# One exponential a row, two-pair copies of transposed P and products one row slot later in the long attention tiles

### What is the reference?

```python
scores = einsum('bhqd,bhkd->bhqk', q, k) * scale
mask = iq >= ik - WIN                    # causal, and 128 keys beyond; S = 4096
attn = softmax(where(mask, scores, -inf), axis=-1)
out = einsum('bhqk,bhkd->bhqd', attn, v)
```

### Which lines change?

In the long tiles (u < 32) the exponential of a row is one instruction over all its columns, where it had been 2048 columns and then the rest, with copies between them. "T", copy and "A" work on groups of two pairs: 4 transposes into one bank of PSUM, one copy of 128x512, products of both pairs. All copies of the long tiles are by ScalarE (every fourth had been VectorE's). The products with V of a group stand in the row slot after that of its transposes, where they had followed two pairs behind. The rest of slot and bank rules is kept. In the short tiles groups are single pairs as before. The accumulated sum of a row is now one number, so that VectorE's sum of the pieces before the reciprocal is gone for all tiles.

```diff
+U_GRP = [(U_PAIR[u] + 1) // 2 if u < 32 else U_PAIR[u] for u in range(NU)]
...
+def group_pairs(g):
+    u = GRP_UNIT[g]
+    j = g - GRP0[u]
+    return range(2 * j, min(2 * j + 2, U_PAIR[u])) if u < 32 else range(j, j + 1)
...
 def on_dve(g):
-    return g % 4 == 3
+    return g >= GRP0[32] and g % 4 == 3
...
-T_BANK = [(4, 5, 7)[g % 3] if g < PAIR0[32] else 4 + g % 2 for g in range(NPAIR)]
+T_BANK = [(4, 5, 7)[g % 3] if g < GRP0[32] else 4 + g % 2 for g in range(NGRP)]
...
-def pieces(n):
-    if n <= 17:
-        return [(0, 128 * n)]
-    return [(0, 2048), (2048, 128 * n)]
...
 for _s in range(NROW + 9):
...
+            a = U_GRP[u] * quarter // 4
+            b = U_GRP[u] * (quarter + 1) // 4
+            p = [("T", GRP0[u] + x) for x in range(a, b)]
+        if _s <= 133:
+            end = GRP0[u] + U_GRP[u] * quarter // 4
+            late = [("A", x) for x in range(_av, end)]
+            _av = end
     m = sorted([((i + 0.45) / len(q), e) for i, e in enumerate(q)]
                + [((i + 0.5) / len(p), e) for i, e in enumerate(p)]
+               + [((i + 1.3) / (len(late) + 0.3), e) for i, e in enumerate(late)]
...
-        if e[0] == "T" and e[1] >= 2:
-            row.append(("A", e[1] - 2))
+        if e[0] == "T" and GRP_UNIT[e[1]] >= 32:
+            row += [("A", x) for x in range(_av, e[1] - 1)] if _s > 133 else []
+            _av = max(_av, e[1] - 1) if _s > 133 else _av
...
 # ScalarE
-                ins = sc.activation(dst, src, AF.Exp,
-                                    bias=mneg[:, s % 4:s % 4 + 1], scale=-1.0,
-                                    accum_out=lp[:, u % 2, hh, x:x + 1])
+                sc.activation(dst, src, AF.Exp,
+                              bias=mneg[:, s % 4:s % 4 + 1], scale=-1.0,
+                              accum_out=lp[:, u % 2, hh:hh + 1]).then_inc(aE, 1)
...
-                if todo:
-                    exp_piece(s - 1, todo.pop(0))
+                    exp_row(s - 1)
...
-                    if seen == 2 and todo:
-                        exp_piece(s - 1, todo.pop(0))
...
-                    n = pair_rows(e)
-                    w = 256 if PAIR_UNIT[e] < 32 else 512
+                    n, w = group_box(e)
                     sc.activation(PTs[e % 4][:n, :w], pt(e)[:n, :w], AF.Copy).then_inc(aEv, 1)
...
 # VectorE
-                v.tensor_reduce(lsum[:, ul % 2, :], lp[:, ul % 2, :, :np_], AX.X,
-                                ALU.add).then_inc(vL, 1)
...
-                v.wait_ge(vL, u + 1)
-                v.reciprocal(rr[:, u % 2, :], lsum[:, u % 2, :]).then_inc(vRc, 1)
+                v.wait_ge(aE, 4 * u + 4)
+                v.reciprocal(rr[:, u % 2, :], lp[:, u % 2, :]).then_inc(vRc, 1)
```

More of the change, by code:

```diff
@@ L69 @@
     CH0.append(CH0[-1] + U_CH[_r // 4])
-PAIR0 = [0]
+U_GRP = [(U_PAIR[u] + 1) // 2 if u < 32 else U_PAIR[u] for u in range(NU)]
+GRP0 = [0]
 for _u in range(NU):
-    PAIR0.append(PAIR0[-1] + U_PAIR[_u])
-NPAIR = PAIR0[-1]
-PAIR_UNIT = [u for u in range(NU) for _ in range(U_PAIR[u])]
+    GRP0.append(GRP0[-1] + U_GRP[_u])
+NGRP = GRP0[-1]
+GRP_UNIT = [u for u in range(NU) for _ in range(U_GRP[u])]
+def group_pairs(g):
+    u = GRP_UNIT[g]
+    j = g - GRP0[u]
+    return range(2 * j, min(2 * j + 2, U_PAIR[u])) if u < 32 else range(j, j + 1)
 def on_dve(g):
-    return g % 4 == 3
-T_BANK = [(4, 5, 7)[g % 3] if g < PAIR0[32] else 4 + g % 2 for g in range(NPAIR)]
+    return g >= GRP0[32] and g % 4 == 3
+T_BANK = [(4, 5, 7)[g % 3] if g < GRP0[32] else 4 + g % 2 for g in range(NGRP)]
 T_PREV = [max([f for f in range(max(0, g - 4), g) if T_BANK[f] == T_BANK[g]], default=None)
-          for g in range(NPAIR)]
+          for g in range(NGRP)]
 DVE_EV, ACT_EV = [0], [0]
-for _g in range(NPAIR):
+for _g in range(NGRP):
     DVE_EV.append(DVE_EV[-1] + on_dve(_g))
@@ L120 @@
 PLAN = []
+_av = 0
 for _s in range(NROW + 9):
@@ L123 @@
     p = []
+    late = []
     if _s >= 5:
@@ L126 @@
         if u < NU:
-            a = U_PAIR[u] * quarter // 4
-            b = U_PAIR[u] * (quarter + 1) // 4
-            p = [("T", PAIR0[u] + x) for x in range(a, b)]
+            a = U_GRP[u] * quarter // 4
[5 more added lines that the diff above has]
+            _av = end
     m = sorted([((i + 0.45) / len(q), e) for i, e in enumerate(q)]
                + [((i + 0.5) / len(p), e) for i, e in enumerate(p)]
+               + [((i + 1.3) / (len(late) + 0.3), e) for i, e in enumerate(late)]
                + [((i + 0.6) / W_SLOT.count(_s), ("W", W_SLOT.index(_s) + i))
@@ L136 @@
         row.append(e)
-        if e[0] == "T" and e[1] >= 2:
-            row.append(("A", e[1] - 2))
+        if e[0] == "T" and GRP_UNIT[e[1]] >= 32:
+            row += [("A", x) for x in range(_av, e[1] - 1)] if _s > 133 else []
+            _av = max(_av, e[1] - 1) if _s > 133 else _av
     if _s == NROW + 8:
-        row += [("A", NPAIR - 2), ("A", NPAIR - 1)]
+        row += [("A", x) for x in range(_av, NGRP)]
     PLAN.append(row)
@@ L238, in build_program @@
     mneg = sb("mneg", 206.5625, [128, 4], F32)
-    lp = sb("lp", 207.75, [128, 2, 4, 3], F32)
-    lsum = sb("lsum", 206.6875, [128, 2, 4], F32)
+    lp = sb("lp", 207.75, [128, 2, 4], F32)
     rr = sb("rr", 206.75, [128, 2, 4], F32)
@@ L282, in build_program @@
     tQK, tT, tAV = sem("tQK"), sem("tT"), sem("tAV")
-    vS, vM, vL, vRc, vEv = sem("vS"), sem("vM"), sem("vL"), sem("vRc"), sem("vEv")
+    vS, vM, vRc, vEv = sem("vS"), sem("vM"), sem("vRc"), sem("vEv")
     aE, aEv = sem("aE"), sem("aEv")
@@ L365, in pt, with pair_rows, group_box @@
             return bank(T_BANK[g])
-        def pair_rows(g):
-            u = PAIR_UNIT[g]
-            return 64 * min(2, U_BLK[u] - 2 * (g - PAIR0[u]))
+        def pair_rows(u, j):
+            return 64 * min(2, U_BLK[u] - 2 * j)
+        def group_box(g):
+            u, js = GRP_UNIT[g], group_pairs(g)
+            return pair_rows(u, js[0]), (256 if u < 32 else 512) * len(js)
         @blk.tensor
@@ L446, in _ @@
                     elif kind == "T":
-                        u = PAIR_UNIT[e]
-                        if e == PAIR0[u]:
+                        u = GRP_UNIT[e]
+                        if e == GRP0[u]:
                             te.wait_ge(aE, 4 * u + 4)
@@ L455, in _ @@
                                 te.wait_ge(aEv, ACT_EV[f + 1])
-                        j, n = e - PAIR0[u], pair_rows(e)
                         if e == 0:
@@ L459, in _ @@
                         h0 = 2 if u < 32 else 0
[L460 to L465, removed]
+                        for j in group_pairs(e):
+                            n = pair_rows(u, j)
+                            for hh in range(h0, 4):
+                                c0 = 256 * (j - group_pairs(e)[0]) + 128 * (hh - h0)
+                                ins = te.transpose(
+                                    pt(e)[:n, c0:c0 + 128],
+                                    P_row(4 * u + hh).ap().bitcast(F32)[:, 128 * j:128 * j + n],
+                                    identf[:])
                         ins.then_inc(tT, 1)
@@ L488, in _ @@
                             te.wait_ge(aEv, ACT_EV[e + 1])
-                        if e == PAIR0[u] and u >= 1:
+                        if e == GRP0[u] and u >= 1:
                             te.wait_ge(aO, u)
-                        j, n = e - PAIR0[u], pair_rows(e)
+                        if u < 32 and e == GRP0[u]:
+                            te.wait_ge(dPT, 16 * (u + 1))
+                            te.wait_ge(dPT1, 16 * (u + 1))
                         g = u % 4
                         w = 256 if u < 32 else 512
-                        both = bf(PTs[e % 4][:n, :w]).rearrange("p (q t) -> p q t", t=2)
@@ L495, in _ @@
[L495 to L520, removed]
+                        for j in group_pairs(e):
+                            n = pair_rows(u, j)
+                            c0 = 256 * (j - group_pairs(e)[0])
+                            both = bf(PTs[e % 4][:n, c0:c0 + w]).rearrange(
+                                "p (q t) -> p q t", t=2)
+                            if u < 32 and j > 0:
+                                for jj in range(2 * j - 2, min(2 * j, U_PAIR[u])):
+                                    n1 = pair_rows(u, jj)
+                                    for t in range(2):
+                                        ins = te.matmul(
+                                            bank(6)[:, 128:256],
+                                            Vs[jj // 2][:n1, 2 * (jj % 2) + t,
+                                                        128 * g:128 * g + 128],
+                                            Td1[:n1, 2 * jj + t, :], start=False, stop=False)
+                                    if jj == U_PAIR[u] - 1:
+                                        ins.then_inc(tH1, 1)
+                            for t in range(2):
+                                val = Vs[j // 2][:n, 2 * (j % 2) + t, 128 * g:128 * g + 128]
+                                first = j == 0 and t == 0
```

(78 more changed lines are left out.)

### Where does the old version spend its time?

The page is one execution under the profiler, slowest core; times in us unless marked ns, Lnnn a source line. Parts: engine busy times, 40 slices in busy tenths (PEclk is TensorE's granted clock), DMA queues, the critical chain, the costliest instruction groups (busy, mean ns, idle before and its releaser), DMA issues.

```text
span 3539.8 us, 55306 instructions; the slowest of 8 cores (3524.0 to 3539.8 us)
## 1 busy us (share of the span) xinstructions
PE 3302.9 (93%) x18759; PEld 1777.2 (50%) x19096; DVE 2343.4 (66%) x4751; ACT 1122.3 (32%) x1736; POOL 120.0 (3%) x106
## 2 busy tenths in 40 slices
PE   6999988888888899889999999999999999999996
PEld 2776655666565555444444444444444444444442
DVE  2665679889888776557655556555576766655556
ACT  0000048889998766534100000000011111200103
POOL 0000000000012011100000000000000000000000
PEclk9999989999999999999999999999999999999998
DMA  9623236656767955688111111321222222211114
GB/s 164 122 60 69 51 74 112 113 116 119 121 121 114 147 107 106 121 226 276 57 39 39 39 39 37 73 76 60 63 98 85 84 102 84 75 51 39 60 39 166
DMA packets 378225, 331.51 MB, mean 94 GB/s; under 512 B 290656, under 2 KB 301024, under 8 KB 368096
## 3 DMA queue, kind: packets, MB, share of 16 engines
q1 hardware_dynamic: 370080, 290.21, 33.7%
q0 software_dynamic: 7872, 37.75, 6.9%
HBM read 238.13 MB, written 71.43 MB: 87 GB/s over the span
## 4 chain that ended last, share of the span: by engine, by line
PE 82%; issue 6%; DMA 4%; DVE 4%; ACT 3%; another core or an unknown queue 0%; SPq 0%; DVEq 0%; POOL 0%; ACTq 0%; POOLq 0%
PE ps L579 34%; PE ps L594 16%; PE ps L406 6%; PE ps L436 5%; PE ps L515 4%; PE ps L462 4%; PE ps L401 3%; PE ps L395 3%; PE ps L478 2%; DMA rd<-rr 2%; DVE Sbig L844 1%; PE ps L503 1%; DMA x2d<-r 1%; PE ps L518 1%; ACT PTs L674 1%
## 5 line engine op out<-in xcount | busy, mean ns | idle before, releaser
L579 PE MATMUL ps<-x2T,dec 128*128 128x512 bf16 x5519 | 1213.0, 380 | 11.5 <-DVE yst L1047 2.8
L579 PEld LDWEIGHTS ps<-x2T,dec 128*128 128x128 bf16 x5632 | 551.6, 98 | 672.2 <-issue 10.1
L594 PE MATMUL ps<-dec,hT 128*128 128x512 bf16 x2603 | 573.7, 379 | 11.7 <-DVE hT L1030 3.2
L844 DVE TENSOR_SCALAR_CACHE_REDUCE Sbig<-ps 128x1024 f32<-128x1024 f32 (+3 forms) x464 | 508.5, 1122 | 58.7 <-PE ps L436 25.7
L594 PEld LDWEIGHTS ps<-dec,hT 128*128 128x128 bf16 x2656 | 259.3, 98 | 326.1 <-issue 18.2
L900 DVE TENSOR_SCALAR dec<-X 128x512 uint16<-128x512 uint16 x792 | 183.5, 288 | 349.6 <-PE ps L594 214.2
L751 ACT ACTIVATE sil<-ps 128x512 f32<-128x512 f32 x176 | 95.7, 595 | 968.0 <-PE ps L579 961.8
L436 PE MATMUL ps<-K,Qt 128*128 128x512 bf16 (+3 forms) x1168 | 360.6, 369 | 35.1 <-DVE Sbig L844 23.8
L643 ACT ACTIVATE Pbig<-Sbig,mneg 128x2048 bf16<-128x2048 f32 x192 | 333.0, 1735 | 37.2 <-DVE mneg L869 35.6
L515 PE MATMUL ps<-PTs,V 128*128 128x256 bf16 (+3 forms) x1190 | 297.6, 310 | 47.5 <-ACT Oraw L663 32.2
L912 DVE TENSOR_TENSOR dec<-dec,X 128x2048 bf16<-128x2048 f16 x264 | 323.5, 1225 | 27.4
(11 more groups left out here) (107 smaller groups left out, 3005.8 us busy)
## 6 DMA issues: line engine op xcount, KB each, us to landing
X<-units_in SPq DMA_DIRECT2D x264, 256.0 KB, 2.7
Rsb<-rd SPq DMA_DIRECT2D x64, 256.0 KB, 5.8
xs<-x_in POOLq DMA_DIRECT2D x7, 2048.0 KB, 19.7
x2d<-r SPq DMA_DIRECT2D x12, 1024.0 KB, 9.8
wq<-wq_in POOLq DMA_DIRECT2D x4, 2048.0 KB, 84.3
qd<-Qst SPq DMA_DIRECT2D x64, 128.0 KB, 1.9
Qt<-qd SPq DMA_DIRECT2D x16, 512.0 KB, 7.3
ond<-Ost SPq DMA_DIRECT2D x16, 512.0 KB, 7.0
```

The source lines that it names most:

```text
L579: ins = te.matmul(bank(4 * (m % 2) + 2 * up + half), wt[:, n, 128 * b:128 * b + 128], x2T[:, 4 * n + b, 512 * half:512 * half + 512], star ...
L594: ins = te.matmul(bank(tt), hT[:, 11 * n + b, 128 * tt:128 * tt + 128], wt[:, n, :], start=(b == 0 and n == 0), stop=(b == 10 and n == 3))
L844: v.tensor_scalar(S_row(s)[:, 1024 * e:1024 * e + wid], sbuf2(n)[:, :wid], -SCALE, None, ALU.mult, ALU.min, accum_out=mm[:, s % 4, e:e + 1 ...
```

### What were the times without the change?

| | before |
|---|---|
| time, median of 3 runs | 3532.63 us |
| span of the profiled execution (core 6, the slowest of 8) | 3539.8 us |
| spans of all cores | 3524.0 to 3539.8 us |
| busy over the span: TensorE, VectorE, ScalarE | 3302.9, 2343.4, 1122.3 us |
| stretch of the long tiles, by the DMA transposes of head 1 | 499.0 to 1109.3 us |
| chain of work that ended last, by engine | PE 82%, issue 6%, DMA 4%, DVE 4%, ACT 3% |

### What was expected?

No engine alone bounded the long tiles before; TensorE would be busiest after, at 528 us and 90%, taking them from about 620 to 587 us. 3532.6 - 33 gives 3499 us, 8 times in 10 between 3468 and 3536.

### What happened to the run time?

The edit saved 1.3% of the run time.

| | before | after |
|---|---|---|
| time, median | 3532.63 us | 3486.15 us |
| ratio, 95% interval | | 0.9869 (0.9856 to 0.9882) |
| span of the profiled execution | 3539.8 us (core 6) | 3481.0 us (core 3) |
| long tiles: first to last issue of the transposing DMA of head 0, median of the cores | 610.8 us | 564.8 us |
| from there to the load that follows the attention loop, median of the cores | 412.1 us | 405.5 us |

The kernel is 46 us faster: 1.31%, by the interval 42 to 51 us. Stage lengths are read from one profiled execution of each kernel, and these two lie 58.8 us apart in span, so that the lengths add up to more than 46. The long tiles became 46.0 us shorter: 608.0 to 616.1 us over the eight cores before, 560.6 to 568.3 after. The short ones, with the handover between the two, became 6.6 us shorter, where the cores of one execution already differ by 13 us.

A forecast was written before the change was run, and what follows sets the result against it.

The forecast's parts named there:

- VectorE's relief of 50 us: Long tiles: VectorE loses 107 copies of 0.419 us, about 45 us, and 32 small sums, some 5 us: 50 us.
- ScalarE's relief of 48 us: Long tiles: 128 rows lose their second exponential piece, 57 us; copies go from 120 to 129 us; about 48 us relieved.
- how the stage was sized: Long tiles, about 620 us: TensorE, staying at 528 us, becomes busiest; at 90% the stage takes about 587 us.
- need not wait for the exponential: Long tiles: products with V read copies made a row earlier, sparing TensorE the exponential ahead of a copy; no size given.
- The named danger, the single buffer Td1: Long tiles: Td1's 6.9 us transfer starts a row later; losing 1 to 2 us a unit beyond gains gives 3545 us.

### Why was the prediction right, and where it was off?

**The main cause.** The gain needs two things together: the products with V one row slot later (the lag), and the work taken from VectorE and ScalarE. The lag takes TensorE out of ScalarE's order: its wait for ScalarE's copies fell from 50.1 to 8.6 us in 500 us of the long tiles. The lag alone, put into the kernel before (with its copy buffers cut in half, so that a slot's copies have room), made the long tiles 24.5 us shorter, of 53.2 us for the whole change on the same chip. Then less work of VectorE counts: useless operations that gave back 39 us of busy time, about the 41 us it had lost, made the long tiles of the kernel after 30.5 us longer. The parts do not simply add: with the lag undone and all the relief kept the kernel was 4.9% slower than before.

**Direction and place: right.** The prediction put the gain into the long tiles and left the rest untouched. They became 46.0 us shorter (610.8 to 564.8 us), where it had said 33. The short tiles and the handover to them became another 6.6 us shorter, which it had not counted and which is less than the 13 us by which the cores of one execution differ there. The time, 3486 us against the predicted 3499, lies inside the range of 3468 to 3536.

**VectorE's relief of 50 us: a fifth too large as work, right that it counts.** VectorE's busy time fell by 41 us (2343.4 to 2302.6). With every fourth copy given back to VectorE, 29 us of busy time, and ScalarE relieved of 22 us by that, the long tiles took 591.5 us (on another chip than the 564.8).

**ScalarE's relief of 48 us: about twice too large.** ScalarE's busy time fell by 25 us (1122.3 to 1097.2). The prediction added up durations: for the second exponential of a row 0.25 us of fixed cost and 0.194 for the read of the accumulator, 57 us in 128 rows, less 9 us for the larger copies. But ScalarE starts an instruction some 0.1 us before the one ahead of it ends, so that each one saved gives back less than it lasts. With the exponential split in two again its busy time rose by 31 us, 0.24 us a row; that leaves some 6 us as the price of the larger copies. The durations themselves are regular. The Trainium skill, ScalarE: Activation LUTs, section What ACT_TABLE_LOAD costs, gives 280 ns plus 0.833 ns a column for an ACTIVATE with a pointer bias. The trace agrees in the rows whose input is read in order, within 1% here: 3.396 us for 3712 columns, where an estimate by the page is 3.372. This term matters less than VectorE's: the 31 us of the split exponentials cost some 12 us of long tiles (577.0 us), on another chip than the kernel after, and with a ratio too uncertain for a verdict.

**The step that was off: how the stage was sized.** The prediction let TensorE become the busiest engine and kept its share at the 90% of before, which gave 587 us, 33 us less. ScalarE stayed the busiest, at 93% (467 of 500 us), with TensorE at 92% and VectorE at 90%. The 90% of before belonged to the order: TensorE stood behind copies that stood behind exponentials. The lag alone, with no work taken away, raised ScalarE's share from 89% to 93% (446 to 463 of 500 us). The prediction named this effect ("need not wait for the exponential") and gave it no time; alone it is worth about half. The two errors worked against each other. With ScalarE's true relief of 25 us the prediction's own sum would have had ScalarE at 535 us, the busiest, and at 90% a stage of some 594 us, 26 us less than its 620. That the forecast came within 13 us is in part luck.

**The named danger, the single buffer Td1: real, but small.** It said that a transfer started a row later should just be in time. In the kernel after ScalarE waited 10.1 us for it in 500 us, 7 times, on one core, and 4.5 to 18.4 us on others; in the kernel before its exponential waited for it 0.2 us at most. That is well under the 1 to 2 us a unit of the danger. It took back a part of the gain and did not decide. The rows were somewhat shorter than the 5 to 6 us it counted with, 4.9 us on average before and 4.6 after. What a second Td1 would give was not tried.

**Not settled.** ScalarE's part is known only from the exponentials, undone on another chip than the kernel after; the two-pair copies were never undone alone. Nor was the lag run with VectorE's relief alone, so the 28.7 us that the rest of the change adds to the lag are not divided between the engines. In the kernel without the lag, long exponentials, two-pair copies and a lower mean granted clock of TensorE (0.90 to 0.94 in the stretch, against 0.99) came together; which of them makes it slower than the kernel before was not separated.

### What carries over to other kernels?

When the engines of one loop are each at 85 to 90% and none is full, look for an operation that one in-order engine must finish before another may go on, and try its consumer a full round later. Here the work taken away came back as time with that, and with the lag undone the same relief came with a loss. A long operation is cheap where nobody waits for what stands behind it, and costly where somebody does: merged exponentials and larger copies came with a gain of 1.3% with the lag and a loss of 4.9% without. Size the gain with the new order's waits, not with the busy share of the old order. Price removed work by busy time, from start to start of instructions that follow each other, and not by adding up their durations.

### What did the runs show of the hardware?

- Instructions of ScalarE that follow each other without a wait overlap: a read of the accumulator lasts 0.19 us, and the copy behind it starts after 0.09; a copy of 128x256 lasts 0.36 us, and the next starts after 0.26. Splitting 128 exponentials in two added 256 instructions and 31 us of busy time.
- An exponential that reads its input at every second column lasts longer than one that reads it in order: 2.13 to 2.19 against 1.99 to 2.04 us for 2048 columns (kernel before), 4.00 to 4.09 against 3.71 to 3.77 us for 4096 (kernel after). Heads 0 and 1 are the ones read in that way.
- A minimum over 640 fp32 columns in SBUF took VectorE 0.815 us, as long as scaling 640 scores out of PSUM with their minimum (0.819 us). The Trainium skill, VectorE: DVE Perf Modes, in the section on the perf-mode tier table, has this reduction at the slowest rate (1x) for every operand. The trace is in line with that at the one width measured.
- The kernel before took about 3533, 3560 and 3557 us on three chips; from the first to the third its long tiles grew by 4.5 us (610.8 to 615.3, median of the cores) and the stretch behind them by 18.5 (412.1 to 430.6). The cores of one chip differ too: the transposing DMA of head 0 landed in 8.3 to 10.3 us (medians of the eight cores, kernel before, first chip, 550 to 1050 us). Stages should be compared on one chip, and over all its cores.
